# Deeper offset pipeline and four 32-column array tiles for the relative values of an attention kernel

**Profile.** How to read it: one execution, slowest core, us unless ns; L and a number is a source line. 1 busy time by engine, 2 the same in 40 slices (tenths; PEclk the granted TensorE clock), 3 DMA queues, 4 the chain that set the end, 5 groups by cost and what they waited for, 6 DMA issues and landing times. The chain is left out here.

```text
span 482.7 us, 11282 instructions; the slowest of 8 cores (469.3 to 482.7 us)
## 1 busy us (share of the span) xinstructions
PE 418.9 (87%) x4287; PEld 285.3 (59%) x4287; DVE 306.4 (63%) x778; ACT 262.0 (54%) x565; POOL 59.9 (12%) x58
## 2 busy tenths in 40 slices
PE   1194498999999988999999999999986969898897
PEld 1184254566666765665666566665665934476797
DVE  2474065666767755665786667777412798987782
ACT  3042576766767764775877667675104223754840
POOL 3000000000000010000000000000003923552450
PEclk9999555569999997998999999999996988999999
DMA  8988899999999999896888888987772000000002
GB/s 187 273 295 284 239 266 299 275 290 313 293 274 316 290 274 291 270 275 223 259 284 299 261 275 282 294 297 210 224 280 67 0 0 1 1 2 0 1 1 87
DMA packets 58406, 100.77 MB, mean 209 GB/s; under 512 B 7472, under 2 KB 23984, under 8 KB 58096
## 3 DMA queue, kind: packets, MB, share of 16 engines
q1 hardware_dynamic: 58064, 99.26, 66.1%
q0 software_dynamic: 288, 0.79, 0.4%
HBM read 53.89 MB, written 45.88 MB: 207 GB/s over the span
## 5 line engine op out<-in xcount | busy, mean ns | idle before, releaser
L718 ACT ACTIVATE bias<-bias,a_low 128x512 f32<-128x512 f32 x128 | 92.5, 723 | 47.3 <-DVE a_low L642 46.4
L642 DVE CUSTOM_DVE_ANT_0 bias<-ap_s,bias 128x512 f32<-128x512 f32 x128 | 88.2, 689 | 25.7 <-DMA bias<-offset_scratch 13.4
L789 PE MATMUL ap_t<-identity,bias 128*128 128x128 f32 x512 | 93.6, 311 | 0.1
L654 DVE COPY a_probs_t<-ap_t 128x512 f32<-128x512 f32 x128 | 88.0, 688 | 4.8 <-PE ap_t L789 4.4
L769 PE MATMUL ap_r<-table,q_st 64*128 64x320 f32 (+2 forms) x192 | 75.1, 439 | 17.2 <-DMA q_st<-q_scratch 8.7
L845 PEld LDWEIGHTS ap_rel<-a_probs_t,rel_w 128*64 128x64 f32 x1792 | 63.2, 140 | 34.4 <-issue 30.8
L845 PE MATMUL ap_rel<-a_probs_t,rel_w 128*64 128x64 f32 x1792 | 79.5, 231 | 0.4 <-DVE a_picked L673 0.4
L789 PEld LDWEIGHTS ap_t<-identity,bias 128*128 128x128 f32 x512 | 60.1, 153 | 32.4 <-issue 27.2
L780 PE MATMUL ap_s<-k_st,q_st 64*128 64x512 f32 x128 | 70.6, 551 | 6.6 <-DVE a_low L642 6.1
L703 ACT ACTIVATE offs<-ap_r 128x640 f32<-128x640 f32 x64 | 44.8, 700 | 24.9 <-PE ap_r L769 22.5
L769 PEld LDWEIGHTS ap_r<-table,q_st 64*128 64x128 f32 x192 | 34.2, 200 | 34.8 <-ACT offs L701 15.0
(11 more groups left out here) (142 smaller groups left out, 543.3 us busy)
## 6 DMA issues: line engine op xcount, KB each, us to landing
offset_scratch<-offs SPq DMA_DIRECT2D x96, 320.0 KB, 4.5
bias<-offset_scratch SPq DMA_DIRECT2D x96, 256.0 KB, 4.8
offset_scratch<-offs SPq DMA_DIRECT2D x32, 256.0 KB, 4.4
bias<-offset_scratch SPq DMA_DIRECT2D x32, 192.0 KB, 4.4
rel_w<-in_table_v SPq DMA_DIRECT2D x8, 640.0 KB, 13.4
q_st<-q_scratch SPq DMA_DIRECT2D x32, 128.0 KB, 5.5
k_st<-k_scratch SPq DMA_DIRECT2D x32, 128.0 KB, 4.7
probs_t<-in_w SPq DMA_DIRECT2D x2, 1024.0 KB, 10.6
```

The lines of the kernel that those rows point to most:

```text
L642: nc.vector.tensor_tensor_reduce(out=bias[:, place], in0=ps_s[:], in1=bias[:, place], scale=1.0, scalar=NEG, op0=ALU.add, op1=ALU.min, acc ...
L654: nc.vector.tensor_copy(probs_t[:, lb % 2, :, h], ps_t[:, n % 2].rearrange("p (c l) -> p c l", c=NT)).then_inc(t_copied, 1)
L718: nc.scalar.activation(bias[:, place], bias[:, place], ACT.Exp, bias=low[:, place:place + 1], scale=-1.0, accum_out=sums[:, lb, h:h + 1]). ...
L789: ins = nc.tensor.transpose(ps_t[:, n % 2, c * P:(c + 1) * P], bias[:, (STEPS * b + t) % BIAS_SLOTS, c * P:(c + 1) * P], identity[:])
```

**Old kernel.**

- time, median of 3 runs (lowest to highest): 495.62 us (491.11 to 499.01)
- profiled execution, own time: 484.38 us
- its span on the slowest core, core 6: 482.7 us (cores: 469.3 to 482.7)
- mean granted TensorE clock, core 6: 0.912 of full speed
- busy in the span: TensorE, VectorE, ScalarE: 418.9, 306.4, 262.0 us
- matmul instructions: 4287

**Computes.**

```python
rel_pos = arange(L)[None, :] - arange(L)[:, None] + 255      # L = 512, table of 511 rows;
rel_k, rel_v = relative_k[rel_pos], relative_v[rel_pos]      # an index past the end gives the last row
scores = einsum('bhld,bhrd->bhlr', Q, K) * 0.25 + einsum('bhld,lrd->bhlr', Q, rel_k)
attn = softmax(scores)
out = einsum('bhlr,bhrd->bhld', attn, V) + einsum('bhlr,lrd->bhld', attn, rel_v)
x = x + out @ Wo.T + bo      # then cross-attention and the feed-forward part
```

**Change tried.**

- Scores run seven steps behind offsets instead of five (LEAD), and the skewed load is issued four slots behind the store instead of two (READ_AFTER). The offset buffers in SBUF grow from 3 to 4, the bias buffers from 6 to 8.
- The relative values use four array tiles of 32 columns (2 positions x 16 elements), each with the probabilities of 2 rows and 16 heads (32 columns), in place of two tiles of 64 columns with 4 rows each (64 columns). The same 8 query rows are done per step, with twice as many matmuls, each of half the weight columns and half the streamed columns.
- The four tiles of one product are disjoint in partitions and rows, so one mask serves them all: VectorE picks 8 steps' worth in one instruction of 128x256, where two instructions of 128x256 picked 4 steps' worth.
- `fold` becomes four matrices, one for each tile. A fold is run once per block of 128 rows instead of twice, with four times the matmuls, each over 64 columns instead of 128.
- At the end the scores' PSUM bank is no longer used as a second place for the relative values.

```diff
-LEAD = 5
+LEAD = 7
+READ_AFTER = 4
-TILE = 4
+TILE = 2
-R_SLOTS, RD_SLOTS, BIAS_SLOTS = 3, 8, 6
+R_SLOTS, RD_SLOTS, BIAS_SLOTS = 4, 8, 8
...
-        self.fold = sb("fold", [P, VPAD])
+        self.pick_mask = sb("pick_mask", [P, TILE])
+        self.fold = sb("fold", [P, TILES, VPAD])
...
-        ps_rel = ps("rel", [P, 2, 4, H, TILE])
+        ps_rel = ps("rel", [P, NG, H, TILE])
...
-                    r, w = slot, slot - 2
+                    r, w = slot, slot - READ_AFTER
...
-                    if w % 4 == 3 and there(w, first, last):
-                        m = w // 4
-                        dve.wait_ge(rel_psum, STEPS * b + 4 * (m + 1))
-                        need(dve, rel_folded, 2 * LBS * b + m // 2 - 1, 2 * LBS * least + m // 2 - 1)
-                        for a in range(TILES):
-                            ins = nc.vector.tensor_tensor(
-                                picked[:, m // 2 % 2, :, m % 2].rearrange("p h (g a i) -> p a g h i", a=TILES, i=TILE)[:, a], rel_at(m, last),
-                                group_mask[:, a].unsqueeze(1).unsqueeze(1).to_broadcast([P, 4, H, TILE]), ALU.mult)
-                        ins.then_inc(rel_picked, 1)
+                    if w % (NG // 2) == NG // 2 - 1 and there(w, first, last):
+                        lb, m = w // NG, w // (NG // 2)
+                        half = slice(m % 2 * NG // 2, (m % 2 + 1) * NG // 2)
+                        dve.wait_ge(rel_psum, STEPS * b + NG // 2 * (m + 1))
+                        need(dve, rel_folded, LBS * b + lb - 1, LBS * least + lb - 1)
+                        nc.vector.tensor_tensor(picked[:, lb % 2, :, half].rearrange("p h g i -> p g h i"), ps_rel[:, half],
+                                                pick_mask[:].unsqueeze(1).unsqueeze(1).to_broadcast([P, NG // 2, H, TILE]), ALU.mult).then_inc(rel_picked, 1)
...
-                for k in range(2):
-                    for j in range(4):
-                        out = ps_out[32 * j:32 * j + 32, k].rearrange("p (q x l) -> p q x l", q=2, x=2)[:, :, x, 64 * part:64 * part + 64]
-                        src = picked[:, m % 2].rearrange("p (q k j) a l -> p k j q (a l)", k=2, j=4)[:, k, j]
-                        ins = nc.tensor.matmul(out, fold[:], src, start=False, stop=(part == 1), skip_group_check=True, tile_position=(0, 32 * j))
+                for a in range(TILES):
+                    for k in range(2):
+                        for j in range(4):
+                            out = ps_out[32 * j:32 * j + 32, k].rearrange("p (q x g a i) -> p x a q g i", q=2, x=2, a=TILES, i=TILE)[:, x, a]
+                            src = picked[:, lb % 2].rearrange("p (q k j) g i -> p k j q g i", k=2, j=4)[:, k, j]
+                            ins = nc.tensor.matmul(out, fold[:, a], src, start=False, stop=(a == TILES - 1), skip_group_check=True,
+                                                   tile_position=(0, 32 * j))
...
-                                ins = nc.tensor.matmul(rel_at(m, last)[rows, g % 4], rel_w[:, at:at + TILE].rearrange("p v d -> p (v d)"),
+                                ins = nc.tensor.matmul(ps_rel[rows, g], rel_w[:, at:at + TILE].rearrange("p v d -> p (v d)"),
```

More of the change, by code:

```diff
@@ L110, in __init__ @@
         self.context_t = held[:, 4 * D + KC * D:4 * D + KC * D + B * KC * 2 * SK].rearrange("p (b c k) -> p b c k", b=B, c=KC)
+        at = 4 * D + KC * D + B * KC * 2 * SK
+        self.k_blocks = held[:, at:at + B * H * SK].rearrange("p (b m h k) -> p b m h k", b=B, m=KC, k=SK)
         self.x_loaded, self.o_loaded = ([sem(f"{n}_loaded{i}") for i in range(B)] for n in ("x", "o"))
@@ L288, in finish_tables @@
                 dve.wait_ge(fold_ready, 1)
-                nc.vector.tensor_reduce(shared.fold[:, 0:DK], identity[:].rearrange("p (k d) -> p d k", d=DK), AX.X, ALU.add).then_inc(fold_ready, 1)
+                for a in range(TILES):
+                    nc.vector.tensor_reduce(shared.fold[:, a, 0:DK],
+                                            identity[:, a * TILE * DK:(a + 1) * TILE * DK].rearrange("p (v d) -> p d v", d=DK), AX.X, ALU.add)
+                dve.wait_ge(mask_made, 3)
+                nc.vector.tensor_reduce(shared.pick_mask[:], shared.group_mask[:].rearrange("p a i -> p i a"), AX.X, ALU.add)
             normalize(0)
@@ L454, in attention_phase @@
         o_sb, identity, offs, bias, q_st, k_st = kept.o_sb, kept.identity, kept.offs, kept.bias, turned.q_st, turned.k_st
-        group_mask, fold, table, rel_w, last_v, values = (shared.group_mask, shared.fold, shared.table, shared.rel_w, shared.last_v,
-                                                          shared.values)
+        pick_mask, fold, table, rel_w, last_v, values = (shared.pick_mask, shared.fold, shared.table, shared.rel_w, shared.last_v,
+                                                         shared.values)
         carrier = sb("carrier", [P, 2])
@@ L462, in attention_phase @@
         probs_t = sb("probs_t", [P, 2, NT, H, P])
-        picked = sb("picked", [P, 2, H, 2, 4 * GROUP])
+        picked = sb("picked", [P, 2, H, NG, TILE])
         out_t = sb("out_t", [P, 2, 4 * P])
@@ L506, in there @@
             return not (first and i < 0) and not (last and i >= 0)
[L508 to L516, removed]
         def row_half(h):
@@ L681, in _ @@
         def _(act):
-            nc.scalar.activation(warm[:], fold[:, 0:1], ACT.Exp)
+            nc.scalar.activation(warm[:], fold[:, 0, 0:1], ACT.Exp)
             def body(b, first, last, least):
@@ L721, in body @@
                     if w % (2 * H) == 0 and there(pair, first, last):
-                        act.wait_ge(rel_folded, 2 * LBS * b + 4 * (pair + 1))
+                        act.wait_ge(rel_folded, LBS * b + 2 * (pair + 1))
                         need(act, o_psum, LBS * b + 2 * pair, LBS * least + 2 * pair)
@@ L730, in _, with fold_rows @@
         def _(pe):
-            def fold_rows(b, m):
-                x, part = m // 2 % 2, m % 2
-                pe.wait_ge(rel_picked, 4 * LBS * b + 2 * (m + 1))
-                for k in range(2):
-                    for j in range(4):
-                        out = ps_out[32 * j:32 * j + 32, k].rearrange("p (q x l) -> p q x l", q=2, x=2)[:, :, x, 64 * part:64 * part + 64]
-                        src = picked[:, m % 2].rearrange("p (q k j) a l -> p k j q (a l)", k=2, j=4)[:, k, j]
-                        ins = nc.tensor.matmul(out, fold[:], src, start=False, stop=(part == 1), skip_group_check=True, tile_position=(0, 32 * j))
+            def fold_rows(b, lb):
+                x = lb % 2
+                pe.wait_ge(rel_picked, 2 * (LBS * b + lb + 1))
+                for a in range(TILES):
+                    for k in range(2):
[4 more added lines that the diff above has]
+                                                   tile_position=(0, 32 * j))
                 ins.then_inc(rel_folded, 1)
@@ L792, in body @@
                     if w % (2 * H) == 0 and there(pair, first, last):
-                        fold_rows(b, 4 * pair + 3)
+                        fold_rows(b, 2 * pair + 1)
                     if w % (2 * H) in (2, 3) and there(pair, first, last):
@@ L805, in body @@
                         lb, g = w // H, w % H
-                        m = w // 4
+                        m = w // (NG // 2)
                         if w % (2 * H) in VALUES_AT:
@@ L830, in body @@
                             pe.wait_ge(t_copied, STEPS * b + H * (lb + 1))
[L831 to L835, removed]
+                        if w % (NG // 2) == 0:
+                            need(pe, rel_picked, 2 * LBS * b + m, 2 * LBS * least + m)
                         chunks = [c for c in range(NT) if not past_table(lb, c)]
@@ L848, in body @@
                         ins.then_inc(rel_psum, 1)
-                        if w % 8 == 1 and w % (2 * H) != 1:
-                            fold_rows(b, (w - 9) // 8)
+                        if w % (2 * H) == H + 1:
+                            fold_rows(b, w // H - 1)
             passes(pe, body)
@@ L930, in rest_phase @@
         mask = sb("mask", [P, B, NT, SK], I32)
-        k_blocks, v_blocks = sb("k_blocks", [P, B, KC, H // KC, SK]), sb("v_blocks", [P, B, PAIRS, 2 * DK])
+        k_blocks, v_blocks = last.k_blocks, sb("v_blocks", [P, B, PAIRS, 2 * DK])
         residual, rows_o, probs_t, w_raw = last.residual, last.rows_o, last.probs_t, last.w_raw
```

**Forecast.** The prediction took TensorE to set the attention phase's pace, with DMA close behind. Full steps -10, last steps -3, fold +2, queue -3 and fill +2 gave -12 us: 484 us, range 470 to 510.

**Outcome.** New time over old: 1.0266, so slower.

The changed kernel took 503.43 us (median of 4 runs, 496.82 to 507.95), the kernel before beside it 493.88 us: a ratio of 1.0266, 95% interval 1.0191 to 1.0342, so 9 to 17 us slower. The ratio is not that of the two medians, because it leaves out executions in which the cores of one die ran at a lower clock and longer than the others. The profiled execution took 501.30 us; its slowest core, core 7, has a span of 499.3 us at a granted clock of 0.870.

What follows compares the result with a forecast made beforehand.

Steps and rivals of the forecast that it cites:

- the fill: Start of the attention phase: two more slots of fill were to cost 2 us.
- Price of an array instruction: Relative values in the attention phase: 14 ns each, 0.45 us for 32, so 0.17 us less a step.
- The rival by which 29 ns is a floor for every instruction: Relative values: 32 take 0.93 us, 0.3 us more a step, about 520 us; slower by over 2% given 0.23.
- Transfers allow 0.1 us a step: Some 105 full attention steps: DMA lets only about 0.1 us of the saving through, 10 us in all.
- The last steps run without DMA and give 3 us: Last 20 attention steps: without DMA, the cheaper relative values were to save 3 us.
- The queue stalls on a store that lands after 4.5 us, worth 3 us: In-order load and store queue: loads four steps behind stores don't stall, and with deeper buffers save 3 us.
- The fold costs 1 to 3 us more: Fold on TensorE: twice the instructions at half the columns, 1 to 3 us more.
- VectorE's masks end few waits: Masks in the attention phase: VectorE loses about 16 us of mask work, which ends few waits.

**Why the prediction was wrong.**

The main cause: TensorE's relative values got cheaper, 0.42 us for a step's 32 matmuls against 0.62 us for 16, but the kernel was paced by data transfers while scores were made, so nothing of that showed; and in the end of the attention phase the doubled instructions came faster than their 16 KB blocks arrived beside the loads of the next phase. TensorE stopped there for 15.4 us (1.8 before), and the end took 30.6 us in place of 21.4. The new tiles with the old distances and buffers gave a ratio of 1.0231 to the kernel before, the whole change 1.0266, the new distances and buffers alone 1.0046 (interval 0.9981 to 1.0112).

The prediction was 12 us faster: 10 for the full steps and 3 for the last ones, 3 for the queue, less 2 for the fold and 2 for the fill. In the profiled executions, mean of the cores, first to last scores took 3.0 us more, the end 9.2 more and the fill 2.7 more. The time of 503.43 us lies inside the stated 470 to 510 us, but on the other side of the kernel before; that is the width of the range and not its mechanism.

- **Price of an array instruction: right.** The estimate was 14 ns and 0.45 us for 32; the trace has 13 ns and 0.42 us. The rival by which 29 ns is a floor for every instruction would have had them at 0.93 us. Its side of the outcome came true, its mechanism didn't.
- **Transfers allow 0.1 us a step: wrong, the first step that failed.** It counted 576 KB, the round trip of the widest blocks, at the highest rate seen, 296 GB/s in one stretch of 30 us, and came to 2.0 us. The 32 narrower steps make the mean 544 KB (304 stored, 240 read back), but the 32 loads of queries and 32 of keys, 128 KB each, add 64 KB a step: 608 KB. Even that is 2.1 us at 296 GB/s; what the kernels kept up was less. From the 32nd to the 112th score the cores moved 281 GB/s in the mean before, 277 in the changed kernel and 280 with the tiles alone, although TensorE's work had become cheaper. The step at full clock went from 2.18 to 2.16 us. With the round trip halved in both kernels it went from 2.07 to 1.93 us, and the change gained 16.6 us between the first and the last scores. With all of it, it lost 3.0 us, which is within the spread of single executions (the changed kernel with its last loads held back, unchanged up to there, had 280.3 us against 284.7). The loss goes with the granted clock, 0.94 in the mean between the 32nd and the 112th score against 0.99 before, where TensorE stood still more often.
- **The last steps run without DMA and give 3 us: wrong, and the step that turned the sign.** The table of the profile before had a DMA share of 0.72 from 345 to 365 us: the loads of the next phase. Beside them the changed kernel's instruction blocks came late. With those loads held back the stretch fell from 30.6 to 21.4 us and its stops from 15.4 to 6.9 us; with the attention's own traffic halved instead, it stayed at 30.9. That it was the blocks is read from the trace: the stream stopped for 3.4 us inside a group of 64 matmuls, a packet of the instruction queue lay inside the stop, and in the kernel with the new tiles and the old distances a stop stood at the same instruction.
- **The queue stalls on a store that lands after 4.5 us, worth 3 us: the stall was there, its price was wrong.** Between 100 and 340 us the queue waited 24.0 us for its own stores, on core 6 before, and 0.4 us on core 7 after. Loads four steps behind the stores and deeper buffers, by themselves, took these waits to 1.2 us and gave no gain that can be measured. The fill was put at 2 us and took 2.7.
- **The fold costs 1 to 3 us more: wrong, and small.** At full clock 64 of the new fold matmuls took 0.90 us (in the kernel with the last loads held back), and 16 of the old ones 0.46 us, so 0.92 for the 32 that they replace.
- **VectorE's masks end few waits: right.** Its mask work fell from 22.5 to 6.7 us, and TensorE's relative values had waited only 0.4 us for it before.
- **The stops ahead of the last scores** (8.8 us, 0.4 before) fell to 1.5 us with half the traffic, so most of them too come from the transfers. How much of them the time feels, where the transfers pace the kernel anyway, stays open.

On instruction supply the Trainium skill, in "Runtime: NRT & Kernel Launch", section "Instruction fetch mechanics", states that an engine's instruction memory is refilled in blocks of 16 KiB, 256 instructions, through a DMA queue of its own, at a cost that is mostly hidden. The trace agrees on the block, 0.84 MB in 51 packets; here the cost was mostly hidden in the kernel before (2.2 us of stops) and not in the changed one (24.2 us).

**What to carry to other kernels.**

Before a busy engine is made faster, add up every transfer of a step, the side loads too. Dividing these bytes by the highest rate seen makes the room look larger than it is; dividing them by the rate measured in the same stretch gives back the measured step in any kernel and proves nothing. A kernel with half the traffic, run with and without the change, shows whether the transfers hide the saving. Cutting a matmul into smaller array tiles can make it cheaper and still cost time, because it raises the rate at which the engine eats instructions; look for idle time with no releaser inside a group of like instructions, and for packets of the instruction queue within it. Heavy loads for the next phase that are started beside such a stretch are part of its price.

**What the runs showed of the hardware that was not expected.**

- **The price of an instruction followed the tiles more than the columns.** In two tiles of 64 columns, matmuls in fp32 took 39 ns each with 64 streamed columns and 33 ns with 32; in four tiles of 32 columns and 32 streamed columns they took 13 ns. Doubling the count and halving the columns at two tiles cost 19% of the whole kernel. Whether the weights' width or the number of tiles sets it wasn't separated. The Trainium skill, in "TensorE: Matmul & The Clock Gate", section "Wait — 56ns, not 53.3ns?", states of back-to-back matmuls that start to start never drops below about 25 ns, however few columns are streamed. The two-tile groups agree with that, at 33 ns; the four-tile groups, at 13 ns, don't, and the measurement decides.
- **The instruction blocks have a limit of their own.** Even with no data packet beside them (the kernel with its last loads held back), five blocks in 22 us were not enough to keep TensorE running: 6.9 us of stops stayed, mean of the cores.
- **The stops are long.** They reached 5.3 us on one core in the changed kernel, where a packet of the instruction queue itself takes 0.9 to 1.3 us (core 7, in the end of the attention phase). What fills the rest of a stop isn't shown.
